# A decoder layer on one core: own semaphores for queries and folds, another order of folds and DMA issues in its attention stage

## The chip, the cores and the metric

One core of one Trainium2 chip runs the whole program. The metric is the device time of one execution in microseconds (us). Engines: PE is TensorE, DVE VectorE, ACT ScalarE, POOL GpSimd and SP SyncE, which here only issues DMAs.

## The reference

Input x is 4 x 512 x 512 in f32; b counts the 4 sequences. Each of three blocks normalizes its input and adds its result to it.

```python
# attention: 16 heads of 128, over low-rank latents
c_kv = lin(h, W_DKV)                    # 128 wide
k, v = lin(c_kv, W_UK), lin(c_kv, W_UV)
q = lin(lin(h, W_DQ), W_UQ)             # latent 384 wide
out = lin(softmax(q k^T / sqrt(128)) v, W_O)
# mixing: rows weighted by softmax((ctx Wq)(ctx Wk)^T), ctx 4 x 512 x 256
# experts: 8 of width 352, the 2 best of each token, and shared ones of width 704
```

## The kernel before

Every product is made of three float32r matmuls on a high and a low part of each operand (`mm3`, lines 294 to 298), so each operand is split: ACT copies the high part out of a PSUM bank, DVE (or, from SBUF, POOL) subtracts it for the low part.

**Folding.** Attention works on the latents. For each head the key and query weights are folded to one matrix m_sb ("M", 128 x 384), the value and output weights to n_sb ("N", 128 x 512) (`fold`, lines 1334 to 1341), read from the tile pack, which holds one head's weights. The work is cut into 64 *units*, u = 0 to 63: 16 heads times 4 sequences, in *visits* of two heads to a sequence. Eight units are a *lap*, with one pair of heads; a loop runs the laps in the middle (`laps`, lines 455 to 465). The next pair is folded in the last four units of a lap, one fold a unit at its end: M, N, M, N (`FOLDS`, line 61).

**A unit.** `iteration(u, lap)` exists for each engine and is cut in four quarters s. PE's (lines 1397 to 1447) makes in each quarter s:

- scores of unit u + 1: qT times ckvT into bank s mod 2;
- in quarters 0 and 2, the product Q of unit u + 2: m_sb times cqT, the query latents, into bank 4;
- in quarter 3, the fold into bank 2;
- one fourth of the product of pT and ckv of unit u - 2;
- output products of n_sb and mixT of earlier units, added to resid by DVE.

DVE takes the maximum of the scores (line 1070), ACT the exp into probs (818) with row sums. The probabilities are transposed by DMA and DVE: sixteen *moves* of 64 KB carry blocks of 32 partitions from probs to regroup (`move_quarter`, line 467): SP issues twelve (571 to 573), ACT four (825). DVE then transposes blocks of 32 x 32 within a partition (`turn_block`, 1058), ACT and POOL split the result to pT (809, 669). The inverse row sums go through DRAM to inv_row, on SP (577, 583). DVE scales the product by it to mix_f (1078), split to mixT by ACT (830) and POOL (676).

**Counters.** The splits of Q and of folds share three semaphores, att_product, att_high and att_split; `split_no` gives the count of each. Ahead of Q, PE waits thus:

```python
if fold_of(u - 1):
    pe.wait_ge(att_split, split_no("F", u - 1, lap))
elif q:
    pe.wait_ge(att_split, split_no("Q", q - 1, lap))
```

**DMAs around it.** Only two sequences' cqT fit in SBUF. In the projection stage SP stores cqT of each sequence to cq_dram (line 557, the *spill*), behind each spill fourteen zero fills of the buffer of sorted rows (559). ACT waits for all spills ahead of its first unit (846, 847), and loads cqT of a later visit after the split of Q in odd units (841). The layout of cq_dram gives each partition one piece of 12 KB. SP loads the heads' weights (`load_head`, 537): after the moves and stores of a unit, in units 0, 5 and 6 of a lap, waiting for the fold that read the old ones.

**The end of attention.** `laps` takes a table of what stands ahead of a unit. Ahead of unit 64 SP loads weights and context of the mixing stage (`mixing_loads`), and ACT, DVE (`mixing_weights`) and POOL (`ctx_low`) split them. `mixing` (366) gives the order of that stage for all engines.

## Time and profile before

| | |
|---|---|
| median of 3 runs | 1557.75 us (1556.46 to 1561.74) |
| profiled execution, its own time | 1556.53 us |
| its span, first to last instruction | 1554.9 us |
| mean granted clock of PE | 0.963 of full |
| DMA, mean over the span | 154 GB/s |

"Busy" is the time in which an engine executes. A wait is idle time of an engine and is put down to what ended it. The granted clock is 1.00 at 2.4 GHz and 0.50 at 1.2 GHz. For DMA issues the duration is that of the issue; the time to landing runs from the issue to the last completion.

### The profile page before, as it was taken

What the parts mean: (1) busy time and instruction counts of PE and PEld (TensorE: products, weight loads), DVE (VectorE), ACT (ScalarE), POOL (GpSimd) and SP (SyncE); (2) the same over time, 40 slices, a digit from 0 to 9 for tenths busy, and PEclk for the clock granted to TensorE, in tenths of its full rate; (3) what the DMA queues carried; (4) which work ended last, traced back from release to release, by engine and by line L of the source; (5) the groups of instructions that cost most, each with busy time, mean ns of one, the idle gap of its engine ahead of it and who ended that gap; (6) DMA issues with size and microseconds to landing.
All of it is one profiled execution on the core that took longest, in us unless ns stands there. A gap on an engine that the chain in (4) does not pass through costs nothing.

```text
span 1554.9 us, 23659 instructions
## 1 busy us (share of the span) xinstructions
PE 1391.9 (90%) x6662; PEld 1146.4 (74%) x6663; DVE 898.0 (58%) x1631; ACT 668.7 (43%) x1426; POOL 616.6 (40%) x521
## 2 busy tenths in 40 slices
PE   4877899898998989989899778889999999999996
PEld 4655677676766767767677556778899888889995
DVE  5625667676777767677677648755533322322554
ACT  2324545455554555555556434432323344444221
POOL 1104445454554555545545861111552222331332
PEclk9989999999999999999999988997999999999998
DMA  4997575766666575666755500012442433352453
GB/s 166 309 309 204 158 194 158 198 178 184 195 165 196 162 198 164 187 187 173 201 143 163 145 27 0 1 56 90 169 177 88 152 130 130 130 185 75 151 162 106
DMA packets 135967, 239.76 MB, mean 154 GB/s; under 512 B 33041, under 2 KB 61713, under 8 KB 130162
## 3 DMA queue, kind: packets, MB, share of 16 engines
q1 hardware_dynamic: 103906, 122.13, 28.5%
q10 hardware_dynamic: 21936, 74.47, 15.4%
q0 software_dynamic: 10080, 42.61, 7.9%
q8 instruction: 22, 0.36, 0.1%
q14 instruction: 23, 0.19, 0.0%
HBM read 120.49 MB, written 43.12 MB: 105 GB/s over the span
## 4 chain that ended last, share of the span: by engine, by line
PE 40%; DMA 14%; ACT 11%; DVE 11%; SPq 9%; issue 9%; ACTq 3%; POOL 2%; DVEq 1%; POOLq 0%
PE bank L296 12%; PE bank L298 11%; PE bank L297 11%; SPq L469 8%; DMA regroup<-probs 6%; DMA picked<-sorted_rows,choice_row 3%; DMA rows<-sorted_rows 3%; DVE negmax L1070 3%; ACT pT L765 3%; ACT probs L818 2%; ACT qT L836 2%; ACTq L469 1%; PE bank L1542 1%; ACT ew L765 1%; PE bank L1506 1%
## 5 line engine op out<-in xcount | busy, mean ns | idle before, releaser
L669 POOL TENSOR_TENSOR pT<-block_t,pT 128x512 fp32r<-128x512 f32 x256 | 328.7, 1289 | 288.1 <-ACT pT L765 288.1
L818 ACT ACTIVATE probs<-bank,negmax 128x512 f32<-128x512 f32 x256 | 176.0, 687 | 370.8 <-DVE negmax L1070 314.2
L1058 DVE STREAM_TRANSPOSE block_t<-regroup 128x512 f32<-128x512 f32 x256 | 179.3, 700 | 48.5 <-DMA regroup<-probs 46.4
L1070 DVE TENSOR_REDUCE negmax<-bank 128x1 f32<-128x512 f32 x256 | 173.5, 678 | 44.1 <-PE bank L298 43.5
L296 PE MATMUL bank<-ew,xT 128*128 128x352 f32 (+1 forms) x544 | 182.3, 335 | 1.8 <-DVE xT L1001 1.5
L298 PE MATMUL bank<-ew,xT 128*128 128x352 f32 (+1 forms) x544 | 176.5, 324 | 0.0
L297 PE MATMUL bank<-ew,xT 128*128 128x352 f32 (+1 forms) x544 | 176.1, 324 | 0.0
L765 ACT ACTIVATE pT<-block_t 128x512 fp32r<-128x512 f32 x256 | 158.6, 621 | 4.2 <-PE bank L298 2.9
L714 POOL TENSOR_TENSOR ew<-ew_raw,ew 128x1408 f32 (+5 forms) x29 | 65.4, 2278 | 192.9 <-ACT ew L765 192.8
L296 PE MATMUL bank<-ckvT,qT 128*128 128x512 f32 x256 | 107.5, 420 | 26.1 <-ACT probs L818 12.9
L676 POOL TENSOR_TENSOR mixT<-mix_f,mixT 128x512 fp32r<-128x512 f32 x64 | 82.7, 1292 | 112.9 <-ACT mixT L765 112.9
L296 PE MATMUL bank<-cqT,m_sb 128*128 128x512 f32 x192 | 81.3, 424 | 49.2 <-DVE n_sb L1001 30.1
L1089 DVE TENSOR_TENSOR resid<-resid,bank 128x512 f32<-128x512 f32 x128 | 85.9, 672 | 62.7 <-PE bank L298 62.7
L296 PE MATMUL bank<-pT,ckv 128*128 128x512 f32 x256 | 111.7, 436 | 10.3 <-POOL pT L669 10.1
L1287 DVE TENSOR_TENSOR hid<-silu_g,bank 128x352 f32<-128x352 f32 x68 | 35.4, 520 | 134.8 <-ACT silu_g L920 134.8
L296 PE MATMUL bank<-n_sb,mixT 128*128 (+1 forms) x256 | 104.1, 406 | 6.5 <-POOL mixT L676 5.1
L1004 DVE SCALAR_TENSOR_TENSOR qT<-bank,qb_now,qT 128x512 fp32r<-128x512 f32 x64 | 48.0, 751 | 102.1 <-ACT qT L836 102.1
L296 PEld LDWEIGHTS bank<-ew,xT 128*128 128x128 f32 x544 | 103.3, 190 | 4.2 <-DVE xT L1001 2.3
L297 PEld LDWEIGHTS bank<-ew,xT 128*128 128x128 f32 x544 | 103.6, 190 | 0.0
L297 PE MATMUL bank<-pT,ckv 128*128 128x512 f32 x256 | 103.0, 402 | 0.0
L298 PEld LDWEIGHTS bank<-ew,xT 128*128 128x128 f32 x544 | 103.0, 189 | 0.0
L298 PE MATMUL bank<-n_sb,mixT 128*128 (+1 forms) x256 | 102.7, 401 | 0.0
(199 smaller groups left out, 3107.3 us busy)
## 6 DMA issues: line engine op xcount, KB each, us to landing
regroup<-probs SPq DMA_DIRECT2D x768, 64.0 KB, 2.1
cqT<-cq_latents ACTq DMA_DIRECT2D x30, 1536.0 KB, 8.1
regroup<-probs ACTq DMA_DIRECT2D x256, 64.0 KB, 2.1
inv_row<-inverse_sums SPq DMA_DIRECT2D x64, 256.0 KB, 3.9
sorted_rows<-zero_rows SPq DMA_DIRECT2D x56, 256.0 KB, 4.1
ew_raw<-gate_up_w POOLq DMA_DIRECT2D x10, 1408.0 KB, 6.2
rows<-sorted_rows SPq DMA_DIRECT2D x36, 256.0 KB, 2.6
sorted_rows<-y_out ACTq DMA_DIRECT2D x36, 256.0 KB, 2.0
```

Source lines behind the costliest of these rows:

```text
L296: pe.matmul(acc, lhs[1], rhs[0], start=first, stop=False)
L297: pe.matmul(acc, lhs[0], rhs[1], start=False, stop=False)
L298: return pe.matmul(acc, lhs[0], rhs[0], start=False, stop=final)
L469: eng.dma_start(regroup[32 * a:32 * a + 32, slot, g], probs[32 * g:32 * g + 32, slot, a]).then_inc(regrouped[slot], 16)
L669: pool.tensor_tensor(pT[:, 1, j, :], block_t[:, j], f32(pT[:, 0, j, :]), ALU.subtract).then_inc(pt_low, 1)
L676: pool.tensor_tensor(mixT[:, x // 2 % 2, x % 2, 1, :], mix_f[:], f32(mixT[:, x // 2 % 2, x % 2, 0, :]), ALU.subtract).then_inc(mixT_low, 1)
L714: op = pool.tensor_tensor(ew[0:rws, pos % 2, 1, c0:c1], ew_raw[0:rws, c0:c1], f32(ew[0:rws, pos % 2, 0, c0:c1]), ALU.subtract)
L765: return act.activation(dst, src, ACT.Copy, scale=scale)
L818: act.activation(probs[:, (u + 1) % 2, :, s, :], bank[s % 2][:].rearrange("p (a k) -> p a k", a=G), ACT.Exp, bias=negmax[:, n % 8:n % 8 + ...
L1058: dve.transpose(block_t[:, j].rearrange("p (b r) -> p b r", r=32), regroup[:, w % 2].rearrange("p g t (j k) -> p (g t) j k", j=QT)[:, :, j ...
L1070: dve.tensor_reduce(negmax[:, n % 8:n % 8 + 1], bank[s % 2][:], AX.X, ALU.max, negate=True).then_inc(negmax_ready, 1)
L1089: dve.tensor_tensor(resid[:, t, :], resid[:, t, :], bank[6 + m % 2][:], ALU.add).then_inc(out_added, 1)
```

## The change

- Q has the counters q_product, q_high, q_low, a fold f_product, f_high, f_low. PE waits ahead of Q for the split of the Q before, and in units 6 and 7 of a lap also for the fold two units back. Folds come in the order M, M, N, N.
- SP issues eight of a unit's moves, ACT four, POOL four at the start of its unit, with a semaphore pool_moved of their own.
- POOL loads cqT, in even units, behind its moves. cq_dram is laid out so that load and spill consist of pieces of 2 KB. POOL, not ACT, waits for the spills.
- SP loads the heads' weights ahead of its moves, in units 0 (M, N), 5 (M) and 7 (N).
- The zero fills leave the projection stage; one is issued at the end of each of SP's units 0 to 55, from a zero tile of 2 KB a partition in place of 512 bytes.
- SP's loads for the mixing stage go ahead of unit 63, the other engines' work on them ahead of unit 65. In the first part of `mixing` the centering and turning of rows come ahead of the turning of probabilities.

```diff
-FOLDS = {4: ("M", 0), 5: ("N", 0), 6: ("M", 1), 7: ("N", 1)}
+FOLDS = {4: ("M", 0), 5: ("M", 1), 6: ("N", 0), 7: ("N", 1)}
-    cq_dram = nc.dram_tensor("cq_latents", [B, P, 2 * KQ * S], F32, kind="Internal").ap()
+    cq_dram = nc.dram_tensor("cq_latents", [B, 2 * KQ, P, S], F32, kind="Internal").ap()
-        zero_rows = sb("zero_rows", [P, P])
+        zero_rows = sb("zero_rows", [P, D])
...
+        def fold_no(u, lap):
+            return len(FOLDS) * (u // LAP + lap) + sum(f <= u % LAP for f in FOLDS)
...
             context(1)
+            for s in range(QT):
+                center3(0, s)
             invert(0, 0)
             invert(0, 1)
-            for s in range(2, QT):
-                score(0, s)
+            for s in range(QT):
+                rows3(0, s)
+                if s < 2:
+                    score(0, 2 + s)
             for s in range(2, QT):
                 invert(0, s)
-            turn(0, 0)
-            turn(0, 1)
             for s in range(QT):
-                center3(0, s)
-                if s < 2:
-                    turn(0, 2 + s)
-            for s in range(QT):
-                rows3(0, s)
+                turn(0, s)
                 stats3(1, s)
...
# SP
-                sp.dma_start(cq_dram[ORDER[b]], f32(cqT[:, b % 2])).then_inc(cq_spilled[b % 2], 16)
-                for i in range(FILL * (LAPS - 1) // B * b, FILL * (LAPS - 1) // B * (b + 1)):
-                    sp.dma_start(sorted_dram[i * P:(i + 1) * P, :].rearrange("p (k c) -> p k c", k=KD),
-                                 zero_rows[:].unsqueeze(1).to_broadcast([P, KD, P])).then_inc(zeroed, 16)
+                sp.dma_start(cq_dram[ORDER[b]].rearrange("k p s -> p k s"),
+                             f32(cqT[:, b % 2]).rearrange("p i k s -> p (i k) s")).then_inc(cq_spilled[b % 2], 16)
...
             def iteration(u, lap):
+                if 0 < u < UNITS - LAP and u % LAP in (0, 5, 7):
+                    h = 2 * (u // LAP + lap + 1)
+                    sp.wait_ge(f_low, fold_no(u - 1, lap))
+                    sp.sem_inc(head_loading, 1)
+                    for kind in {0: "MN", 5: "M", 7: "N"}[u % LAP]:
+                        load_head(kind, h + (u % LAP > 0))
                 if has(u):
...
-                    for d in range(1, G):
+                    for d in range(2):
                         for g in range(G):
-                            move_quarter(sp, slot, g, (g + d) % G)
+                            move_quarter(sp, slot, g, (g + d) % G, regrouped)
...
                 if 0 <= u < UNITS - LAP:
-                    if u and u % LAP == 0:
-                        for kind, f in (("M", u - 2), ("N", u - 1)):
-                            sp.wait_ge(att_split, split_no("F", f, lap))
-                            sp.sem_inc(head_loading, 1)
-                            load_head(kind, 2 * (u // LAP + lap + 1))
-                    if u % LAP in (5, 6):
-                        sp.wait_ge(att_split, split_no("F", u - 1, lap))
-                        sp.sem_inc(head_loading, 1)
-                        load_head(fold_of(u - 1)[0], 2 * (u // LAP + lap) + 3)
+                    sp.dma_start(sorted_dram[bass.ds((u + lap * LAP) * P, P), :], zero_rows[:]).then_inc(zeroed, 16)
...
-            laps(sp, iteration, {UNITS: mixing_loads})
+            laps(sp, iteration, {UNITS - 1: mixing_loads})
...
# POOL, ahead of its quarters
+                if has(u):
+                    pool.wait_ge(exp_done, QT * (u + 1) + lap * (QT * LAP))
+                    pool.sem_inc(moving, 1)
+                    hold(pool, blocks_turned, QT * (u - 1) + lap * (QT * LAP))
+                    pool.sem_inc(moving, 1)
+                    for g in range(G):
+                        move_quarter(pool, u % 2, g, (g + 3) % G, pool_moved)
+                q = u + 1
+                if has(q) and q % 2 and q // 2 + 2 < VISITS:
+                    visit = q // 2 + 2
+                    pool.wait_ge(q_product, q + 1 + lap * LAP)
+                    pool.sem_inc(moving, 1)
+                    pool.dma_start(f32(cqT[:, visit % 2]).rearrange("p i k s -> p (i k) s"),
+                                   cq_dram[visit % B].rearrange("k p s -> p k s")).then_inc(cq_loaded[visit % 2], 16)
...
+            for b in range(2):
+                pool.wait_ge(cq_spilled[b], 16 * B // 2)
+            laps(pool, iteration, {UNITS + 1: lambda: ctx_low(0), UNITS + 3: lambda: inverse_std(0)})
...
# ACT
-                            move_quarter(act, u % 2, g, g)
+                            move_quarter(act, u % 2, g, (g + 2) % G, regrouped)
...
-                        if q % 2 and q // 2 + 2 < VISITS:
-                            visit = q // 2 + 2
-                            act.dma_start(f32(cqT[:, visit % 2]), cq_dram[visit % B]).then_inc(cq_loaded[visit % 2], 16)
...
-            for b in range(2):
-                act.wait_ge(cq_spilled[b], 16 * B // 2)
...
# PE
-                            if fold_of(u - 1):
-                                pe.wait_ge(att_split, split_no("F", u - 1, lap))
-                            elif q:
-                                pe.wait_ge(att_split, split_no("Q", q - 1, lap))
+                            if q:
+                                pe.wait_ge(q_low, q + lap * LAP)
+                            if u % LAP in (6, 7) and fold_of(u):
+                                pe.wait_ge(f_low, fold_no(u - 2, lap))
```

## Rows read from the trace of the kernel before

**Rows 1.** The page: busy time, share of the span and instructions of each engine.

```profile
PE 1391.9 (90%) x6662; PEld 1146.4 (74%) x6663; DVE 898.0 (58%) x1631; ACT 668.7 (43%) x1426; POOL 616.6 (40%) x521
```

**Rows 2.** Windows, units of one lap: length, engines busy, clock, DMA share, GB/s.

```profile
514.00:524.50 10.50, 10.50 (x47) 8.49 (x46) 8.12 (x14) 6.32 (x15) 6.41 (x5) 1.00 0.65 183
524.50:537.10 12.60, 11.84 (x48) 8.46 (x48) 7.92 (x15) 6.22 (x15) 6.38 (x5) 1.00 0.65 181
...
561.10:574.80 13.70, 11.60 (x47) 8.76 (x47) 9.99 (x16) 6.78 (x15) 6.77 (x6) 1.00 0.73 197
...
600.90:613.50 12.60, 12.51 (x47) 10.03 (x48) 8.04 (x14) 6.05 (x14) 5.12 (x4) 0.86 0.60 165
```

**Rows 3.** Timeline of PE: an M fold, the next unit's begin, its N fold.

```profile
555.48 0.83 PE L1338 MATMUL bank<-pack 128*128 128x128 f32 x6
...
558.47 0.40 PE L296 MATMUL bank<-ckvT,qT 128*128 128x512 f32 x1
...
569.02 1.02 PE L1341 MATMUL bank<-pack 128*128 128x512 f32 x2
```

**Rows 4.** Waits, whole span: us in total, times, longest.

```profile
ACT probs L818 <- DMA regroup<-probs: 54.5, 16, 4.3
...
PE bank L296 <- DVE n_sb L1001: 30.1, 14, 2.2
...
PE bank L296 <- DVE m_sb L1001: 17.8, 14, 1.9
```

**Rows 5.** Timeline after an N fold: start, duration, engine, instruction.

```profile
571.97 0.39 PE L296 MATMUL bank<-ckvT,qT 128*128 128x512 f32 x1
...
574.23 0.68 DVE L1001 SCALAR_TENSOR_TENSOR n_sb<-bank,n_sb 128x512 f32 x1
...
574.96 0.50 PE L296 MATMUL bank<-cqT,m_sb 128*128 128x512 f32 x1 [2.13 <-DVE n_sb L1001]
```

**Rows 6.** Moves' issue durations and landings (ns, us), and the page's DMA issues.

```profile
L469 SPq DMA_DIRECT2D regroup<-probs x12: 513/589/837, 834.3 to 841.8; - x12
...
DMA to landing us min/median/max: 1.9/2.0/7.0
...
cqT<-cq_latents ACTq DMA_DIRECT2D x30, 1536.0 KB, 8.1
```

**Rows 7.** Windows, three units of the last lap.

```profile
835.00:865.00 30.00, 30.00 (x130) 24.22 (x129) 23.27 (x38) 18.25 (x41) 21.55 (x17) 1.00 0.50 124
```

**Rows 8.** POOL's own DMAs: direct ones (ns min/median/max), an indirect one.

```profile
L690 POOL DMA_DIRECT2D ew_raw<-gate_up_w x10: 547/550/739, 1030.8 to 1390.2; - x10
...
L693 POOL DMA_DIRECT2D ew_raw<-down_w x30: 526/536/577, 1031.5 to 1391.9; - x30
...
1109.51 0.96 POOL L736 DMA_INDIRECT sorted_rows<-xn,choice_row  x1 [0.30 <-issue]
```

**Rows 9.** Landing of head loads: all 32, and the one issued at 568.8.

```profile
DMA to landing us min/median/max: 2.8/3.9/10.3
...
DMA to landing us min/median/max: 8.6/8.6/8.6
```

**Rows 10.** Fills by line; chain and timeline of PE at the start of attention.

```profile
L559 SPq DMA_DIRECT2D sorted_rows<-zero_rows x56: 541/890/1856, 39.4 to 105.4; - x56
...
89.64 6.75 DMA cq_latents<-cqT
...
92.12 0.39 PE L298 MATMUL bank<-cqT,m_sb 128*128 128x512 f32 x1
97.98 0.80 PE L296 MATMUL bank<-ckvT,qT 128*128 128x512 f32 x1 [5.47 <-DVE qT L1004]
```

**Rows 11.** Windows and a wait at the end of attention.

```profile
883.00:914.00 31.00, 20.25 (x66) 14.98 (x67) 10.89 (x15) 7.56 (x12) 22.10 (x17) 0.80 0.28 77
914.00:943.00 29.00, 22.72 (x78) 16.73 (x78) 19.19 (x43) 11.63 (x22) 9.40 (x7) 0.68 0.05 19
...
PE bank L296 <- POOL pT L669: 10.1, 6, 5.7
```

More of the change, by code:

```diff
@@ L307, in decoder_kernel @@
         ALL = slice(None)
-        splits, count = {}, 0
-        for u in range(-2, END):
-            for kind, unit, here in (("Q", u + 2, True), ("F", u, u < UNITS - LAP and u % LAP in FOLDS)):
-                if here and 0 <= unit < UNITS:
-                    count += 1
-                    splits[kind, unit] = count
-        PER_LAP = LAP + len(FOLDS)
-        assert splits["Q", 2 * LAP] - splits["Q", LAP] == PER_LAP
-        def split_no(kind, unit, lap):
-            return splits[kind, unit] + PER_LAP * lap
+        def fold_no(u, lap):
+            return len(FOLDS) * (u // LAP + lap) + sum(f <= u % LAP for f in FOLDS)
         def has(unit):
@@ L465, in laps, with move_quarter @@
                 iteration(u, 0)
-        def move_quarter(eng, slot, g, a):
-            eng.dma_start(regroup[32 * a:32 * a + 32, slot, g], probs[32 * g:32 * g + 32, slot, a]).then_inc(regrouped[slot], 16)
+        MOVED = 16 * G * (G - 1)
+        def move_quarter(eng, slot, g, a, done):
+            eng.dma_start(regroup[32 * a:32 * a + 32, slot, g], probs[32 * g:32 * g + 32, slot, a]).then_inc(done[slot], 16)
         def pv_bank(v):
@@ L814, in iteration @@
                         if s == 0 and has(u - 1):
-                            act.wait_ge(regrouped[(u - 1) % 2], 16 * G * G * ((u - 1) // 2 + 1) + lap * (16 * G * G * LAP // 2))
+                            act.wait_ge(regrouped[(u - 1) % 2], MOVED * ((u - 1) // 2 + 1) + lap * (MOVED * LAP // 2))
+                            act.wait_ge(pool_moved[(u - 1) % 2], 16 * G * ((u - 1) // 2 + 1) + lap * (16 * G * LAP // 2))
                         act.wait_ge(negmax_ready, n + 1 + tiles)
@@ L905, in first_scores @@
                 exp_tile(0, 1)
-            laps(act, iteration, {UNITS: mixing_weights, UNITS + 2: lambda: project_part(0), UNITS + 3: first_scores})
+            laps(act, iteration, {UNITS + 1: mixing_weights, UNITS + 2: lambda: project_part(0), UNITS + 3: first_scores})
             mixing(ctx_part, project_part, exp_tile, scale_probs, turn_part, none, none, none, rows3_part, none, none, var4_act,
@@ L1055, in turn_block @@
                     if j == 0:
-                        dve.wait_ge(regrouped[w % 2], 16 * G * G * (w // 2 + 1) + lap * (16 * G * G * LAP // 2))
+                        dve.wait_ge(regrouped[w % 2], MOVED * (w // 2 + 1) + lap * (MOVED * LAP // 2))
+                        dve.wait_ge(pool_moved[w % 2], 16 * G * (w // 2 + 1) + lap * (16 * G * LAP // 2))
                     hold(dve, pt_low, QT * (w - 1) + j + 1 + tiles if w else 0)
@@ L1081, in iteration @@
                     if s == 2 and has(q):
-                        dve.wait_ge(att_high, split_no("Q", q, lap))
-                        low_bias(qT[:, q % 2, 1, :], bank[4][:], qb_now[:, q % 2:q % 2 + 1], qT[:, q % 2, 0, :]).then_inc(att_split, 1)
+                        dve.wait_ge(q_high, q + 1 + lap * LAP)
+                        low_bias(qT[:, q % 2, 1, :], bank[4][:], qb_now[:, q % 2:q % 2 + 1], qT[:, q % 2, 0, :]).then_inc(q_low, 1)
                     if outs_of(u, s):
@@ L1091, in iteration @@
                         kind, j = fold_of(u)
-                        dve.wait_ge(att_high, split_no("F", u, lap))
-                        fold_low_part(kind, 2 * (u // LAP + lap + 1) + j, j, (u // LAP + lap + 1) % 2, bank[2]).then_inc(att_split, 1)
+                        dve.wait_ge(f_high, fold_no(u, lap))
+                        fold_low_part(kind, 2 * (u // LAP + lap + 1) + j, j, (u // LAP + lap + 1) % 2, bank[2]).then_inc(f_low, 1)
                     if s == 1 and u == UNITS - LAP:
-                        dve.wait_ge(att_split, split_no("F", u - 1, 0))
+                        dve.wait_ge(f_low, fold_no(u - 1, 0))
                         dve.memset(ob_ones, 1.0).then_inc(ob_spread, 1)
@@ L1173, in first_scores @@
                 var3(0)
-            laps(dve, iteration, {UNITS: mixing_weights, UNITS + 2: lambda: project_low(0), UNITS + 3: first_scores})
+            laps(dve, iteration, {UNITS + 1: mixing_weights, UNITS + 2: lambda: project_low(0), UNITS + 3: first_scores})
             mixing(none, project_low, score_max, invert3, turn_low, stats3, var3, center3, rows3_low, none, add, var4,
@@ L1401, in iteration @@
                 if has(u + 1):
-                    pe.wait_ge(att_split, split_no("Q", u + 1, lap))
+                    pe.wait_ge(q_low, u + 2 + lap * LAP)
                 for s in range(QT):
@@ L1425, in iteration @@
                         if fold_of(u - 1):
-                            pe.wait_ge(att_split, split_no("F", u - 1, lap))
+                            pe.wait_ge(f_low, fold_no(u - 1, lap))
                         pe.wait_ge(pack_loaded[kind], 16 * h + 16)
-                        fold(kind, h, bank[2]).then_inc(att_product, 1)
+                        fold(kind, h, bank[2]).then_inc(f_product, 1)
                     if s == 3 and u == UNITS - LAP:
```

18 lines of the change are left out of this document (10 added, 8 removed).

## The prediction, as written before the changed kernel was run

> **What bounds the kernel now.** I began with the page's totals [rows 1]: PE is busy for 90% of the span and no other engine comes near, so time can only be won where PE waits or runs at half clock. Cut into slices, the attention stage (about 90 to 900 us) is the part where PE has holes; the expert stage after 1100 us runs nearly without them, and the change does not touch it.
>
> So I cut one lap, eight units from 514.0 to 613.5 us, at its unit borders [rows 2]. A unit with no fold and no late data takes 10.5 us, and PE is busy for all of it: this is the floor, 45 matmuls (12 scores, 9 for Q, 12 for PV, 12 for the output). The lap takes 99.5. A fold adds 0.83 of PE time [rows 3], so the floor of a lap is 8 x 10.5 + 4 x 0.83 = 87.3, and 12.2 us of a lap are stalls.
>
> Who causes them stands in the table of waits [rows 4]. PE waits 30.1 + 17.8 = 47.9 us for n_sb and m_sb, 14 times each, once for each of the 28 folds of seven laps, so 6.8 us a lap. The timeline shows why [rows 5]: the matmul that waits reads cqT and m_sb, not n_sb. Q and folds share one counter, and PE's wait ahead of the next Q demands the count after the fold, which DVE finishes (its last step starts at 574.23 and takes 0.68) when PE has long run dry (since 572.4). Unit 600.9 to 613.5 has clock 0.86 [rows 2]: after the wait the granted clock is at its lower level (1.2 of 2.4 GHz) for a while, 12.6 x 0.14 = 1.8 us. Together 8.6 of the 12.2.
>
> The other 3.6 come in even units, e.g. 524.5 to 537.1: ACT waits for regroup, 54.5 us in 16 times [rows 4]. SP issues 12 moves a unit, 0.59 us each, so 7.1 us before the last is out [rows 6]. A move lands 2.0 us later, but one that meets the 1.5 MB load of cqT lands after 7.0 [rows 6].
>
> The last laps show what is left without both: no fold, no cqT load, PE busy 30.00 of 30.00 [rows 7]. DVE is busy 23.27 there and ACT 18.25, so with these instructions neither sets the pace.
>
> **The change, part by part.**
>
> 1. *Own counters and the order M M N N.* PE waits ahead of Q only for the last Q's split, and for a fold made two units earlier. The 47.9 us go, and the clock falls behind them with them: 8.6 a lap. Late next would be DVE: the unit from 561.1, with an N fold, has 9.99 busy of the 11.3 that PE needs (10.5 + 0.83) [rows 2], and two N folds now follow each other. It fits, with 1.3 us to spare. If it didn't, scores would wait for the exp behind DVE's maximum.
>
> 2. *Regrouping on three queues.* SP goes from 12 moves to 8 and is through after 4.7 us, ACT keeps 4, POOL gets 4. What a move costs on POOL isn't in the trace. Nearest are its own direct DMAs: 0.54 or 0.55 us each, for 96 or 128 rows of 2 to 11 KB [rows 8]. The far end is an indirect one, 0.96 and 0.30 ahead of it, 1.26 together; the near end is nothing at all, had POOL's engine been idle then anyway. I take 0.55, since kind and size are nearest: 2.2 us a unit.
>
> 3. *cqT load on POOL in 2 KB pieces.* 30 issues leave ACT. On POOL, the lower bound is one issue at 0.55; the upper is six times that, 3.3, were each of the six pieces a row charged as one issue. I take 1.1. POOL's own work in a unit is 6.41 [rows 2], so an even unit has 6.4 + 2.2 + 1.1 = 9.7 of 10.5. Queued behind these issues are the subtractions for pT block 3 and mixT; PE needs pT block 3 in the last quarter of its unit, some 8 us in, while POOL reaches it after about 1.6 (the previous block) + 3.3 = 5 us and ends it at 6.3. Cover: 1.7 us, gone when the issues cost over 5. The load now comes early in the even unit and is read two units later, 21 us, against 8 for landing, so nothing waits for it. SP's late moves still meet it, but in another ring and among 2 KB pieces, so they shouldn't wait behind 12 KB ones. These two edits take most of the 3.6 a lap.
>
> 4. *Head loads ahead of SP's moves* (units 0, 5, 7 of a lap). SP waits there for DVE's fold, about 2.9 us after PE has begun the unit (574.91 against 571.97) [rows 5], and then issues one load or two. Its eight moves then end 8 to 9 us in instead of today's 7.1; landed at 11, they are still ahead of ACT's first exp of the next unit, some 12 us in (10.5, then the scores and DVE's maximum). The load lands 3.9 later in the median [rows 9], 6.8 us in. PE's fold needs it 8.3 us in (558.47 to 569.02, less the 2.3 that it lost waiting) [rows 3]: 1.5 us of cover. Today one of these loads meets the cqT load and lands after 8.6 [rows 9].
>
> 5. *Zero fill, one a unit.* 56 fills leave the queue ahead of attention, each 0.89 on SP [rows 10], and stand at the end of SP's units, which have become 2.4 us shorter. Their 256 KB add a sixth of a cqT load to a unit, hidden while regroup has slack. The larger memset on POOL ends long before the first row statistics: nothing.
>
> 6. *Start of attention.* The last cqT spill is issued behind 14 fills and lands at 96.4; ACT's first qT waits for it, and PE for ACT until 97.98, though PE had that Q ready at 92.5 and the two steps between take 1.5 [rows 10]. After the change nobody but POOL waits for spills: 4 us, and 2 more for the low clock after PE's long hole. The pipeline then fills with SP sending 12 moves a unit; with 8, I take 4 us. Sum 10; bounds 4 and 14.
>
> 7. *End of attention.* From 883 to 914 PE is busy 20.25 of 31.00 at clock 0.80 [rows 11]. POOL stands in front of the last pT blocks waiting for a context load that SP queued behind 24 moves, and PE waits for POOL 10.1 us, once for 5.7. The loads go out a unit earlier and POOL's, ACT's and DVE's work on them comes a unit later. I take 8; bounds 3 and 12.
>
> 8. *New order in the mixing prologue.* The same instructions. Bounds 3 us lost and 4 won (PE has 6.28 idle of 29.00 there [rows 11]); I take 1.
>
> **Sum.** Seven laps x 12.2 = 85. I leave 2.5 a lap, one clock fall (1.8) and 0.7 of new waits around parts 3 and 4, so 68. With 10, 8 and 1 that is 87. The profiled execution took 1556.5 (span 1554.9), so 1470; the median of the runs lies 1.2 above it: **1471 us**. With nothing left over and the upper bounds: 85 + 14 + 12 + 4 = 115, so 1443.
>
> The Trainium skill, "DMA: Bandwidth & Descriptors", section "Issuing engines are not separate DMA queues", says that queues of different engines share the same 16 DMA engines and that spreading over them saves only issue time. By that, part 3 wins nothing from a third queue; it is the second rival below. No row here has three queues at work together.
>
> **The rivals.**
>
> *POOL becomes the bound.* If each issue costs as an indirect one does, 1.26 [rows 8], a unit is 6.4 + 4 x 1.26 + 0.6 = 12.1 on POOL and a lap 97, 2.5 less than now: 1557.7 - 18 (seven laps) - 19 (parts 6 to 8) = 1521. For it: POOL's issues are charged to the engine that also computes, unlike ACT's. Against: the rows of 0.55. Chance 0.09. The Trainium skill, "SBUF — State Buffer", section "Who interferes with whom", has descriptor writing on GpSimd blocked while DVE uses both ports; by its list DVE's few two-port operations in a lap are not enough for this. No run here shows that.
>
> *The DMA engines are the bound.* They are busy for 0.65 of a fold-free unit of 10.5 [rows 2]; fills and smaller pieces raise that. If regroup stays as late as now, the 3.6 a lap stay: 1471 + 7 x 3.6 - 7 x 0.7 = 1491. Chance 0.14. The collision is seen; whether piece size cures it isn't.
>
> *Head loads come late.* If PE waits 2 us in units 5 and 7, each with a clock fall of 1.8: 7 x 7.6 = 53, less the 17 that I left over: 1507. Chance 0.10.
>
> *Slower: POOL's issues cost more than all that is won.* Were each of the six pieces an indirect issue, a unit would be 6.4 + 5.0 + 3.8 = 15.2, and 62 units x (15.2 - 12.4) = 174 lost against 19 won: 1713. It decides from 6.3 us of issues a unit on (12.4 + 0.3 - 6.4). Every direct DMA of POOL in the trace speaks against it. Chance 0.04.
>
> *It doesn't do what it says*: the wait on the last Q's split could come as late as the fold's did. That split runs before DVE's last maximum and transpose of the unit, over 2 us ahead of PE's need. Chance 0.02, half of it near no change and half about 1540.
>
> **The numbers.** The forecast itself has 0.61 (1443 to 1485). 1446 to 1520 leaves out the luckiest end and most of the POOL rivals. A measurement of this kernel can tell about 0.3%, 5 us, from no change. Faster 0.95, same 0.01, slower 0.04.
>
> **What would show it.** Right: no PE wait on n_sb or m_sb; fold units near 11.3, others 10.5, a lap of 88 to 90; Q's first split at about 94 rather than 98; no POOL wait of 5 us near 890. Wrong: POOL busy over 10 in even units and PE waiting for pT or mixT from POOL; ACT or DVE waiting for regroup more than 10 us in all; PE waiting for pack in units 5 and 7; a lap over 93.

## The result, and the profile after

The changed kernel takes **1508.2 us** in the median of 4 runs (1507.6 to 1510.2) where the kernel before took 1557.1 beside it: ratio **0.969, 95% interval 0.9656 to 0.9723**. That is 48.9 us faster; 86 were forecast. The profiled execution took 1510.2, its span is 1508.5.

The page's busy time by engine answers to [rows 1]:

```profile
PE 1376.2 (91%) x6662; PEld 1139.3 (76%) x6663; DVE 904.7 (60%) x1631; ACT 667.2 (44%) x1426; POOL 765.1 (51%) x807
```

PE's work is the same, POOL has 148 us more than before. No PE wait on n_sb or m_sb is left, against 47.9 us in [rows 4]. Waits for regroup are left (engine and line, what it waited for: us in total, times, longest):

```profile
ACT probs L827 <- DMA regroup<-probs: 46.4, 14, 5.7
...
DVE block_t L1062 <- DMA regroup<-probs: 38.4, 13, 5.2
```

ACT had 16 such waits before and has 14 now. Where they fall shows in one lap cut as in [rows 2] (length, then busy PE, PEld, DVE, ACT, POOL, clock, DMA share, GB/s). The borders of both cuts are the moments at which DVE takes the reciprocals of a unit's row sums, which is some time after PE has begun the unit:

```profile
473.20:483.00 9.80, 8.85 (x36) 6.12 (x35) 7.76 (x14) 5.96 (x14) 6.77 (x7) 1.00 0.87 255
483.00:496.90 13.90, 11.28 (x47) 8.23 (x46) 7.89 (x15) 6.19 (x15) 8.29 (x9) 1.00 0.70 200
496.90:507.00 10.10, 10.10 (x45) 8.17 (x44) 8.03 (x15) 6.32 (x15) 9.15 (x10) 1.00 0.78 222
...
540.40:553.30 12.90, 12.90 (x55) 10.10 (x54) 10.09 (x17) 6.78 (x15) 10.72 (x14) 1.00 0.82 243
...
sum 92.50, PE 88.93 PEld 69.62 DVE 68.92 ACT 51.64 POOL 69.75; mean PE 11.12 PEld 8.70 DVE 8.62 ACT 6.45 POOL 8.72
```

The lap takes 92.5 us, 99.5 before, 88 to 90 forecast. The six laps from unit 8 to unit 56 take 558.8 us, 93.1 each, where they took 595.2, 99.2 each. Six of its units have PE busy from border to border, the one from 540.4 with an N fold too (12.9; an N fold costs more PE time than the 0.83 of an M fold, which I had taken for both). Most of the loss stands in one place: the second unit of the lap is 13.9 long where 10.1 would do, and PE idles 2.62 there. The other five units in its place, 8 apart, take 13.3 to 15.8. Each of the six follows a unit in which SP sends two head loads ahead of its moves. SP's timeline there:

```profile
473.55 0.86 SPq L534 DMA_DIRECT2D pack<-heads_w  x2
474.70 6.35 SPq L464 DMA_DIRECT2D regroup<-probs  x8
```

POOL's timeline in the same unit:

```profile
472.06 1.97 POOL L464 DMA_DIRECT2D regroup<-probs  x4
474.03 0.88 POOL L675 DMA_DIRECT2D cqT<-cq_latents  x1
```

and the transfers issued from 472 to 483, with the median time from issue to landing in the last column:

```profile
cqT<-cq_latents POOLq DMA_DIRECT2D x1, 1536.0 KB, 12.9
regroup<-probs SPq DMA_DIRECT2D x8, 64.0 KB, 7.3
...
regroup<-probs POOLq DMA_DIRECT2D x4, 64.0 KB, 2.0
...
regroup<-probs ACTq DMA_DIRECT2D x4, 64.0 KB, 8.0
```

POOL sends its moves at 472.06 and they land after 2.0. SP waits for the last fold's split, sends the head loads, and reaches its first move at 474.70, behind the cqT load of 474.03. Its moves land after 7.3, and ACT's four, which also go out behind the load, after 8.0. In the next unit ACT and DVE wait for them:

```profile
487.99 0.69 ACT L827 ACTIVATE probs<-bank,negmax 128x512 f32<-128x512 f32 x1 [4.77 <-DMA regroup<-probs]
488.01 0.71 DVE L1062 STREAM_TRANSPOSE block_t<-regroup 128x512 f32<-128x512 f32 x1 [4.28 <-DMA regroup<-probs]
```

The stretches after the last lap answer to [rows 11]:

```profile
815.90:833.00 17.10, 11.98 (x47) 8.14 (x45) 10.99 (x20) 8.52 (x19) 17.07 (x20) 0.98 0.83 208
833.00:864.00 31.00, 21.93 (x76) 15.80 (x76) 19.50 (x17) 7.57 (x12) 24.89 (x20) 0.89 0.14 39
864.00:893.00 29.00, 17.30 (x62) 12.56 (x63) 17.32 (x31) 9.63 (x19) 9.86 (x7) 0.74 0.05 18
```

POOL is busy for 17.07 of 17.10 us and then for 24.89 of 31.00, and later PE has 17.30 busy of 29.00 at a granted clock of 0.74. From the beginning of unit 62 (815.9) to the end it is 692.6 us; before it was 689.5 (from 865.4). So the end gained nothing. Of the signs that the prediction named for being wrong, two are met: ACT and DVE wait for regroup more than 10 us in all, and a lap takes over 93 in the mean of six.

### The profile page after: what moved, and what is told of

It is laid out like the page before. It is cut to its first block, busy times and chain, and to the rows that moved or that the text cites. A ratio compares the mean times of both kernels' runs of the same rounds, so it can differ in the third digit from the quotient of the medians.

```text
span 1508.5 us, 23970 instructions
## 1 busy us (share of the span) xinstructions
PE 1376.2 (91%) x6662; PEld 1139.3 (76%) x6663; DVE 904.7 (60%) x1631; ACT 667.2 (44%) x1426; POOL 765.1 (51%) x807
## 4 chain that ended last, share of the span: by engine, by line
PE 24%; DMA 8%; DVE 6%; POOL 6%; ACT 5%; issue 4%; ACTq 1%; SPq 0%; DVEq 0%; POOLq 0%
PE bank L299 7%; PE bank L301 6%; PE bank L300 6%; DMA picked<-sorted_rows,choice_row 4%; DMA rows<-sorted_rows 3%; POOL pT L660 2%; PE bank L1546 1%; ACT ew L773 1%; DVE xn L989 1%; PE bank L1510 1%; PE bank L1563 1%; POOL resid L692 1%; POOL picked L763 1%; DVE xnT L1004 1%; DMA regroup<-probs 1%
## 5 line engine op out<-in xcount | busy, mean ns | idle before, releaser
L464 POOL DMA_DIRECT2D regroup<-probs x256 | 127.2, 503 | 29.9 <-ACT probs L827 25.4
L299 PE MATMUL bank<-pT,ckv 128*128 128x512 f32 x256 | 110.1, 430 | 10.7 <-POOL pT L660 10.7
L1093 DVE TENSOR_TENSOR resid<-resid,bank 128x512 f32<-128x512 f32 x128 | 85.5, 668 | 52.7 <-PE bank L301 52.5
L299 PE MATMUL bank<-n_sb,mixT 128*128 (+1 forms) x256 | 104.0, 406 | 7.4 <-POOL mixT L682 6.0
L301 PE MATMUL bank<-n_sb,mixT 128*128 (+1 forms) x256 | 102.4, 400 | 0.0
L300 PE MATMUL bank<-n_sb,mixT 128*128 (+1 forms) x256 | 102.2, 399 | 0.0
```

The source lines that it names most:

```text
L299: pe.matmul(acc, lhs[1], rhs[0], start=first, stop=False)
L300: pe.matmul(acc, lhs[0], rhs[1], start=False, stop=False)
L301: return pe.matmul(acc, lhs[0], rhs[0], start=False, stop=final)
L464: eng.dma_start(regroup[32 * a:32 * a + 32, slot, g], probs[32 * g:32 * g + 32, slot, a]).then_inc(done[slot], 16)
L1093: dve.tensor_tensor(resid[:, t, :], resid[:, t, :], bank[6 + m % 2][:], ALU.add).then_inc(out_added, 1)
```

## The experiments

Every kernel was timed in 5 rounds beside the kernel before, on chips on which that one took 1562 to 1564. I therefore compare ratios; a difference of two is certain to about 0.004, some 6 us. Times inside a profile are those of one execution. They can be compared within a stage, while the stretch from unit 62 to the end differs by up to 8 us between profiles with the same order of work there (681.1 to 689.7). "Changed" is the changed kernel with 0.969. A lap is read from the profile, from unit 32 to unit 40. The times expected of the first four were written for a chip with 1557, those of the others for one with 1562.

**Part 1 alone** (on the kernel before: `FOLDS` in the order M M N N, `q_*` and `f_*` counters; the two single head loads follow the folds' order and go ahead of the moves, the pair stays behind).

```diff
-FOLDS = {4: ("M", 0), 5: ("N", 0), 6: ("M", 1), 7: ("N", 1)}
+FOLDS = {4: ("M", 0), 5: ("M", 1), 6: ("N", 0), 7: ("N", 1)}
...
-                    pe.wait_ge(att_split, split_no("Q", u + 1, lap))
+                    pe.wait_ge(q_low, u + 2 + lap * LAP)
```

> The kernel before with part 1 alone: own counters for queries and folds, folds ordered M M N N (the head load of each fold goes with its order, the pair for unit 4 and 6 of the next lap stays behind SP's moves, everything else as before). Theory A, the fold waits were 8.6 us a lap by themselves and part 1 alone takes them: about 1557 - 60 + up to 15 for waits on regroup that now come later = 1500 to 1512, and no PE wait on m_sb or n_sb. Theory B, the fold waits hid late moves, and with 12 moves on SP and a cqT load on ACT the time turns into waits for regroup: 1525 to 1540, with ACT waiting for regroup over 80 us. If part 1 gives nothing by itself: 1555.

Measured 1541.3, ratio 0.9859 (0.9836 to 0.9882): 22 us, theory B. The fold waits are gone, and the waits for regroup have more than doubled, from 54.5 in 16 times [rows 4]:

```profile
ACT probs L814 <- DMA regroup<-probs: 123.8, 30, 5.4
...
DVE block_t L1053 <- DMA regroup<-probs: 86.9, 31, 4.3
```

A fold wait and a late move had stood in the same time. Taking one away uncovers the other. In the profile the six laps from unit 8 on take 588.6 against 595.2, so only 1.1 us a lap are gained. Where the rest of the 22 stands the profiles don't settle: they have 6.5 of it behind unit 62, less than that stretch varies by.

**Third queue back to SP**, in the changed kernel.

```diff
-                    for d in range(2):
+                    for d in (0, 1, 3):
                         for g in range(G):
...
-                        move_quarter(pool, u % 2, g, (g + 3) % G, pool_moved)
```

> The changed kernel with POOL's four moves a unit put back on SP (12 there, 4 on ACT); cqT load still on POOL. Theory A, the third queue is what gets the moves out in time: SP is through 2.4 us later in each unit, and behind the head loads even later, so each unit 1 of a lap loses 2 to 4 us and other units some tenths: 1520 to 1535. Rival, the queues share the DMA engines and the third queue gives nothing: 1504 to 1511, with the end of attention (815 to 860 us), where POOL was the busiest engine, 2 to 5 us shorter.

Measured 1515.5, ratio 0.9705 (0.9675 to 0.9735) against 0.969: no difference in the time, as the rival had it. But the profile shows two differences that cancel. Up to the beginning of unit 62 the kernel with twelve moves on SP is the slower one: its six laps take 567.1 us against 558.8, and 1.7 more are lost behind them. From there on it is 8.0 us faster (684.6 against 692.6): the last output product of attention starts 52.7 us after unit 62 begins, and 59.2 in the changed kernel, where POOL also issues moves. So 6.5 of the 8.0 stand there. The third queue pays in the laps even here, and by these two profiles costs nearly as much at the end. Its full worth shows once the head loads are out of its way, in the run before the last one.

**Head loads behind the moves** in unit 0 of a lap.

```diff
-                if 0 < u < UNITS - LAP and u % LAP in (0, 5, 7):
+                if 0 < u < UNITS - LAP and u % LAP in (5, 7):
...
+                if 0 < u < UNITS - LAP and u % LAP == 0:
+                    sp.wait_ge(f_low, fold_no(u - 1, lap))
+                    sp.sem_inc(head_loading, 1)
+                    for kind in "MN":
+                        load_head(kind, 2 * (u // LAP + lap + 1))
```

> The changed kernel with the two head loads of unit 0 of a lap put behind SP's moves, as before; those of units 5 and 7 stay ahead. Theory A, the 3.5 us that unit 1 of each lap loses come from SP's two head loads and POOL's cqT load ahead of its moves: unit 1 of a lap 13.9 -> 10.6 to 11.5, seven laps, 1484 to 1492, ACT's wait for regroup from 46 us to under 20. Theory B, the load of the DMA engines with the cqT load makes the moves late whatever the order: 1505 to 1510. Theory C, the loads behind the moves hit the next unit's moves instead: 1508 to 1520.

Measured 1485.1, ratio 0.9512 (0.9488 to 0.9537): 28 us gained, theory A, and a little more than it gave. Windows of the lap's first two units and the sum of all eight:

```profile
460.50:470.50 10.00, 8.80 (x36) 6.07 (x35) 7.73 (x14) 5.92 (x14) 6.76 (x7) 1.00 0.91 268
470.50:480.60 10.10, 10.10 (x45) 8.18 (x44) 8.11 (x14) 6.22 (x15) 8.34 (x9) 1.00 0.74 239
...
sum 89.30, PE 88.10 PEld 69.83 DVE 69.24 ACT 51.77 POOL 69.80; mean PE 11.01 PEld 8.73 DVE 8.66 ACT 6.47 POOL 8.73
```

The second unit takes 10.1 and the lap 89.3. In the profile the six laps take 537.0 against 558.8: 22 of the 28 us stand in these six units. SP's timeline in the first unit:

```profile
457.70 4.98 SPq L464 DMA_DIRECT2D regroup<-probs  x8
...
464.43 0.96 SPq L534 DMA_DIRECT2D pack<-heads_w  x2
```

POOL's timeline there:

```profile
459.36 1.97 POOL L464 DMA_DIRECT2D regroup<-probs  x4
461.33 0.88 POOL L679 DMA_DIRECT2D cqT<-cq_latents  x1
```

and the landing of SP's and ACT's moves, in the last column of the page of transfers:

```profile
regroup<-probs SPq DMA_DIRECT2D x8, 64.0 KB, 2.3
...
regroup<-probs ACTq DMA_DIRECT2D x4, 64.0 KB, 7.1
```

The cqT load is the same and goes out at the same place on POOL. But SP's moves now start 3.6 us ahead of it instead of 0.7 behind, and land after 2.3 instead of 7.3. ACT's four still go out behind the load and take 7.1. They do little harm, since ACT has issued the last by 464.4: the exp that needs them waits 0.82 us. So here a move must be ahead of the load, or early enough to bear 7 us. The DMA share is no lower than before (0.91 and 0.74 in these two units, against 0.87 and 0.70), so the load of the DMA engines was not the bound.

**End and prologue as before** (parts 7 and 8 undone).

```diff
-            laps(sp, iteration, {UNITS - 1: mixing_loads})
+            laps(sp, iteration, {UNITS: mixing_loads})
...
-            for s in range(QT):
-                center3(0, s)
             invert(0, 0)
             invert(0, 1)
+            for s in range(2, QT):
+                score(0, s)
...
+            turn(0, 0)
+            turn(0, 1)
+            for s in range(QT):
+                center3(0, s)
```

> The changed kernel with the end of attention and the order of the mixing prologue as before (parts 7 and 8 undone). Theory A, these two edits lose time here, since DVE's subtraction for qkw (7.95 us for one of 0.69) and its centring ran beside POOL's adds and moves: 1495 to 1504, and the subtraction back under 1.5 us. Theory B, the stretch from 815 to 860 us is bound by POOL's added moves, whatever the order: 1505 to 1510. Theory C, the edits gained 3 to 9 us as forecast and POOL's moves lost more: 1511 to 1517.

Measured 1495.8, ratio 0.9582 (0.9556 to 0.9608): 17 us better than the changed kernel, theory A and a little more. The profile gives 9.5 of it to the time after unit 62, and some 3 to unit 59, which was late in the changed kernel's profile but in none of the others with three queues. The subtraction took 0.88. Whether it was the cause wasn't settled by this; the run that gives it to POOL, below, speaks against it.

**Both** of these edits together.

> The changed kernel with the head loads of unit 0 behind SP's moves, the end of attention as before and the mixing prologue in its old order: both gains so far together. If they are independent, the ratio is 0.9512 x 0.9582 / 0.969 = 0.9406, 1466 to 1473. If the gain of the restored end came only from units that ran late for other reasons (unit 59 took 13.5 in the changed kernel and 10.5 in both other runs), it is nearer 1478 to 1484.

Measured 1477.6, ratio 0.9453 (0.9423 to 0.9482): between the two cases, 0.0059 better than with the head loads alone. This kernel is the base of the later runs.

**Prologue alone as before**, head loads behind the moves.

> The changed kernel with the head loads of unit 0 behind SP's moves and only the mixing prologue in its old order; the loads and the work at the end of attention stay where the change put them. Theory A, the new prologue order (part 8) is what costs 8 us between unit 62 and the router: 1468 to 1476. Theory B, the later work of ACT, DVE and POOL at the end of attention (part 7) costs it: 1480 to 1487.

Measured 1479.6, ratio 0.9461 (0.9431 to 0.9491). The time lies between the two theories. It has nearly all of the 0.0059, so it is part 8 that costs, about 8 us, and part 7 gains nothing beside three queues that these runs can tell. PE's timeline where the prologue begins, first with the new order (head loads behind, else as changed):

```profile
858.31 1.09 PE L1488 MATMUL bank<-ident,xn 128*128 128x128 f32 x4 [3.39 <-DVE xnT L1008]
860.93 1.09 PE L1488 MATMUL bank<-ident,xn 128*128 128x128 f32 x4 [1.53 <-DVE xnT L1008]
863.55 1.94 PE L1495 MATMUL bank<-ident,probs 128*128 128x128 f32 x8 [1.53 <-DVE xnT L1008]
```

and with the old one:

```profile
857.59 1.94 PE L1497 MATMUL bank<-ident,probs 128*128 128x128 f32 x8 [3.20 <-DVE pT L1010]
860.18 2.14 PE L1490 MATMUL bank<-ident,xn 128*128 128x128 f32 x8 [0.65 <-DVE pT L1010]
862.77 2.28 PE L1490 MATMUL bank<-ident,xn 128*128 128x128 f32 x8 [0.45 <-DVE xnT L1010]
```

In the new order each block of transposes of xn waits 1.5 us or more for DVE to have split the one before it. In the old order scores and transposes of probs stand between, and PE has eight matmuls at a time. The two kernels are 5.2 us apart, counted from unit 62, at the first of the mixing products. The other profiles say the same: from the last output product of attention to the first mixing product it is 24.0 to 24.8 us in the five with the new order and 18.2 to 19.2 in the nine with the old one. That is some 5.5 us of the 8; where the others are lost is not shown.

**Latents in one piece of 12 KB**, still issued by POOL, head loads behind the moves.

```diff
-    cq_dram = nc.dram_tensor("cq_latents", [B, 2 * KQ, P, S], F32, kind="Internal").ap()
+    cq_dram = nc.dram_tensor("cq_latents", [B, P, 2 * KQ * S], F32, kind="Internal").ap()
```

> The changed kernel with the head loads of unit 0 behind SP's moves, and the latents spilled and loaded as rows of 12 KB in one piece, as before, still issued by POOL. Theory A, moves wait behind large packets, so piece size is what part 3 gains: even units lose 1 to 3 us each as in the kernel before, ACT waits for regroup over 50 us again, 1500 to 1530. Theory B, only the queue and the time of the load matter: 1482 to 1489.

Measured 1485.2, ratio 0.9509 (0.9481 to 0.9537) against 0.9512. With three queues piece size makes no difference that can be measured, and theory A falls. ACT does wait more for regroup, 29.5 us against 13.2, but the six laps take 538.3 against 537.0. With twelve moves on SP the size was not tested.

**The subtraction for qkw on POOL**, head loads behind the moves.

```diff
+                pool.wait_ge(mixw_high, 1)
+                pool.tensor_tensor(qkw[:, 1, :, :], qkw_raw[:], f32(qkw[:, 0, :, :]), ALU.subtract).then_inc(mixw_high, 1)
...
-                dve.wait_ge(mixw_high, 1)
-                low(qkw[:, 1, :, :], qkw_raw[:], qkw[:, 0, :, :]).then_inc(mixw_high, 1)
```

> The changed kernel with the head loads of unit 0 behind SP's moves and the subtraction for qkw (two operands in SBUF) done by POOL instead of DVE; POOL's costs 1.3 us. Theory A, DVE's 7 us there are a wait for POOL's back-to-back subtractions, which holds up mix_f and, through it, the last output matmuls: DVE's mix_f follows its neighbour within 1 us and the end comes 3 to 7 us earlier, 1478 to 1482. Rival, that lateness is covered by POOL, which bounds this stretch anyway and gets 1.3 us more: 1484 to 1488.

Measured 1484.5, ratio 0.9502 (0.9472 to 0.9532) against 0.9512: the long wait on DVE (last section) is real and costs nothing that can be measured. Theory A falls.

**Zero fills back in the projection stage**, on the base of 0.9453.

> The kernel with the head loads of unit 0 behind SP's moves and the end and prologue as before (0.9453 of the kernel before), with the zero fills put back into the projection stage. Parts 5 and 6: POOL alone waits for the latents' spill now, and the first Q doesn't. Theory A, moving the fills is worth what unit 0 and unit 4 start earlier in the changed kernel than in the one with part 1 alone (4.8 and 4.6 us), since SP's 14 fills hold up the spills and its first moves: 4 to 7 us lost, 1481 to 1486. Theory B, with nobody but POOL waiting for a spill, the place of the fills is free and the units get shorter DMA queues: 0 to 3 us won, 1474 to 1478.

Measured 1481.9, ratio 0.9487 (0.9463 to 0.9511): some 5 us lost, though the intervals overlap. The first Q is not later (unit 0 begins at 104.8, in the base at 105.2), but unit 1 takes 18.1 instead of 12.3, since SP's first moves go out behind 14 fills. SP's timeline (`L557` are the fills, `L466` the moves):

```profile
92.55 16.34 SPq L557 DMA_DIRECT2D sorted_rows<-zero_rows  x14
109.42 6.28 SPq L466 DMA_DIRECT2D regroup<-probs  x8
```

ACT waits there up to 10.3 us for regroup. From unit 8 to unit 56 the kernels take 537.2 and 537.8: one fill in each unit costs nothing.

**cqT load back on ACT**, 12 KB, same base; ACT waits for the spills again.

> The same base (0.9453), with the cqT load back on ACT in rows of 12 KB and the wait for the spills with it. Theory A, part 3 gains since on ACT the load went out in the middle of the even unit and SP's and ACT's moves of the next unit met it: ACT waits for regroup over 50 us, even units 12 rather than 10.3, 1500 to 1520. Theory B, with the head loads behind the moves, and moves on three queues, the load has time on any queue: 1475 to 1482; the start loses some 4 us in either case, as ACT's first qT waits for a spill again only if the fills were ahead of it, which they aren't.

Measured 1481.4, ratio 0.9463 (0.9439 to 0.9488) against 0.9453: theory B. ACT does wait for the spill ahead of its first qT, until 94.88:

```profile
94.88 0.69 ACT L840 ACTIVATE qT<-bank,qb_now 128x512 fp32r<-128x512 f32 x1 [5.47 <-DMA cq_latents<-cqT]
```

In the run with part 1 alone, with 14 fills ahead of the spill, it was 97.59. But there the spill was also issued later, at 92.23 instead of 89.73, and took as long to land (5.3 us against 5.1): the fills ahead of it hardly delayed it. The projection stage ran at different granted clocks in the two profiles of this comparison (1.00 from 78 to 93 us, 0.89 in the base), so the start must be counted from PE's first Q, here and in the base:

```profile
90.41 0.47 PE L299 MATMUL bank<-cqT,m_sb 128*128 128x512 f32 x1 [1.34 <-DVE ckv L1036]
...
93.15 0.47 PE L299 MATMUL bank<-cqT,m_sb 128*128 128x512 f32 x1 [1.33 <-DVE ckv L1042]
```

From there unit 0 begins 15.4 us later in this kernel and 12.1 later in the base, so the wait for the spill costs 3.3. But unit 1 takes 9.3 instead of 12.3, and at unit 4 only 0.3 are left. The loss that I wrote of is real at unit 0 and gone four units later.

**Third queue back to SP once more**, same base.

> The same base (0.9453), with POOL's four moves back on SP (12 there, 4 on ACT). Theory A, the third queue pays once the head loads are out of the way: SP's last move is out 2.4 us later, units with a cqT load lose 1 to 2.5 us, 1487 to 1515. Theory B, as in the changed kernel itself (0.9705 against 0.969), it gives and takes the same: 1473 to 1482, with POOL free at the end of attention (PE's waits for pT there from 10 us to under 5).

Measured 1503.3, ratio 0.9613 (0.9587 to 0.9639): 25 us lost, theory A. Two units that follow one with a cqT load (10.1 and 10.46 in the base), and the sum of the lap (89.7 in the base):

```profile
484.10:495.20 11.10, 10.75 (x47) 8.40 (x46) 7.89 (x14) 6.20 (x15) 6.38 (x5) 1.00 0.78 222
...
505.30:517.90 12.60, 11.39 (x48) 8.63 (x48) 7.93 (x15) 6.22 (x15) 6.39 (x5) 1.00 0.74 204
...
sum 91.90, PE 89.14 PEld 69.42 DVE 68.42 ACT 51.44 POOL 54.30; mean PE 11.14 PEld 8.68 DVE 8.55 ACT 6.43 POOL 6.79
```

SP's twelve issues take 8.0 us from 495.04 on and meet the cqT load of 496.77; the twelve land after 6.7 in the median, against 2.9 for eight in the same unit of the base.

**No third queue for the last four units**, same base.

```diff
-                    for d in range(2):
+                    for d in (0, 1) if u < TAIL else (0, 1, 3):
...
-                if has(u):
+                if has(u) and u < TAIL:
                     pool.wait_ge(exp_done, QT * (u + 1) + lap * (QT * LAP))
```

> The kernel with the head loads of unit 0 behind SP's moves and the end and prologue as before (0.9453), with the third queue used where it pays and not at the end: for the last four units SP issues 12 moves again and POOL none (no head load or cqT load is left there). Theory A, POOL is the bound from about 815 us of the changed kernel on, and its four moves and their waits are part of it: PE's waits for pT and mixT there fall by 3 to 6 us, 0.941 to 0.943 of the kernel before, 1470 to 1475. Rival, POOL's adds and subtractions alone fill this stretch, or SP's later moves cost as much: 0.944 to 0.948, 1475 to 1482.

Measured 1475.6, ratio 0.9443 (0.9417 to 0.9469) against 0.9453: no difference, the rival. With mixing loads and their work where they were before, POOL's moves are not what fills the end: the last output product of attention starts 57.7 us after unit 62 begins, 56.5 in the base. With the changed kernel's own places they are, as the first run without the third queue shows (52.7 against 59.2). The two together, those places and twelve moves on SP in the last units, were not tried with the old prologue.

## Why the prediction was right in sign and 37 us too hopeful

The kernel is faster, and 1508.2 lies inside the range of 1446 to 1520, but 37 us above the forecast of 1471 and outside the stretch of 1443 to 1485 that I had called likeliest. It lies next to the 1507 of the rival *Head loads come late*. That is chance: its mechanism, PE waiting for pack in units 5 and 7, did not occur. The account in ratios times 1557: part 1 gives 22 us (0.9859). Parts 2 and 3 on top, and POOL in place of ACT waiting for the spills, give 58 (0.9487, the run with the fills put back). The fills' move gives 5 (0.9453). The sum is 85, and the forecast was 86. The changed kernel has 49 of it, since its head loads take 28 back and its prologue 8.

*Step 1* was right in mechanism, and wrong in size: I took 8.6 us a lap, 60 in all, and alone it gives 22, of which the profile shows 1.1 a lap. *Steps 2 and 3* were to take most of 3.6 a lap, 25 us, and take 58. I had added two waits that covered each other. The sum of the two steps, 85 against 80 measured, was nearly right for that reason, while its two terms were not. The profiles agree: of 595.2 us for six laps, part 1 takes 6.6 and parts 2 and 3 take 51.4, 9.7 a lap together of the 12.2 that I had called stalls.

Of these two, the third queue matters. POOL's moves cost 0.50 each and the cqT load 0.88, as taken (0.55 and 1.1). With three queues the load may go out on ACT or on POOL and in 2 or 12 KB (0.9463, 0.9453; 0.9509, 0.9512). With twelve moves on SP step 3 does matter: part 1 alone is at 0.9859, and with the load on POOL and the fills in the units it is at 0.9613, of which the fills account for 0.0034 if they count alike. That leaves 33 us for step 3 without step 2, and the six laps, 588.6 and 555.8 us, are 33 apart too. Whether its queue, its earlier time or its small pieces do it no run separates. With three queues my reason, small pieces among which the moves don't wait, was wrong. What counts there is whether the moves are out ahead of the load.

*Step 4* is the one that failed. It said that SP's eight moves "end 8 to 9 us in", land at 11, and are "ahead of ACT's first exp of the next unit". I had counted from PE's first score product of the unit, and here that is

```profile
469.20 0.40 PE L299 MATMUL bank<-ckvT,qT 128*128 128x512 f32 x1
```

From there the fold's split was done 4.1 us in instead of 2.9, SP's first move went out 5.5 in, and the eight took 6.35 instead of 4.7. They were out 11.9 us in (481.05) and landed up to 7 later, so that ACT's exp stood at 18.8, though it could have started at 14.0. So the issue was 3 us later than I had summed up, which with a landing of 2.3 would have been nearly covered, and the landing was 5 us longer. I gave them a landing of 2 us although the row with 7.0 for moves that meet the cqT load was on my list [rows 6], and although the same edit moved them behind that load. I looked at each queue by itself and not at the order across queues. The rival for this step looked at units 5 and 7, where nothing was late; PE never waited for a pack.

*Step 5* cost nothing in the units, as said, and gained about 5 us at the first of them, where attention starts. *Step 6* promised 10. PE's wait for the first qT fell from 5.47 [rows 10] to 1.62. Unit 4 begins at 146.0 against 148.8 before, but the projection stage ran at a lower granted clock in the changed kernel's profile: 0.89 against 0.96 from 78 to 93 us. Counted from PE's first Q, unit 4 begins 5.6 us earlier (53.0 against 58.6). The reason was not the one I gave. With the wait for the spill put back, 0.3 us are lost by unit 4; with twelve moves on SP, 2.4; with the fills put back, 6.4. So the gain comes from SP's first moves, which no longer stand behind 14 fills. The wait for the spill, from which I had expected 4 us and 2 more for the clock, gives next to nothing.

*Step 7* gained nothing (0.9461 against 0.9453 for the old place, the profiles 3 us apart in PE's time). POOL no longer waits for a context load, but it has adds, subtractions and that subtraction of 2.34 us to do in any order: in the base with everything in its old place the windows read

```profile
793.10:811.00 17.90, 12.67 (x51) 8.74 (x50) 11.70 (x20) 8.53 (x19) 17.87 (x20) 1.00 0.62 166
```

POOL is busy for 17.87 of 17.90. I took the wait of 10.1 us for the cost, when behind it was a full engine, and step 2 filled it further. Without POOL's moves the step does work: with twelve on SP and step 7 in place the last output product of attention starts 52.7 us after unit 62 begins, against 57.2 to 58.5 in the three kernels with twelve on SP and the old places. That is one profile, and some 5 us that step 2 took away. *Step 8* had bounds of 3 us lost and 4 won, and lost 8, as far as ratios tell: I counted PE's idle time as room for the new order, and didn't follow which split each block of transposes waits for.

*The rivals.* POOL as the bound of the laps: no, it has 6.8 to 10.7 of each unit. DMA engines as the bound: no, the lap of 89.3 runs at the same share. What it foretold, waits for regroup that stay, came true by another mechanism, the order of issue. The Trainium skill, "DMA: Bandwidth & Descriptors", section "Issuing engines are not separate DMA queues", says that several queues save only the time of issue. The trace agrees, and here that time decides: 8.0 us of issues on SP or 5, and on one side of the cqT load or the other, is 25 us of the kernel.

## What to carry to other kernels

Where transfers of several queues share the DMA engines, write down the order in which they go out across all queues, and price each landing by the transfer issued just ahead of it anywhere. Small urgent transfers go ahead of a big one, and a wait in front of them on their own queue undoes this. Two causes of waiting that fall in the same time don't add: price one edit with the other undone. An edit that looks free can be dear: loads put first in their queue took back 28 us, a third of what the other parts had won. The kernel with these loads, the end and the prologue as before, 0.9453, beats both kernels of this case. And two equal times don't show that an edit does nothing: look whether one stage lost what another won.

## What the runs showed of the hardware that I had not expected

DVE's subtraction for qkw reads two operands in SBUF. Before, it took 0.69 us. In the changed kernel it took 7.95, and DVE's next work began only then:

```profile
845.28 7.95 DVE L1004 SCALAR_TENSOR_TENSOR qkw<-qkw_raw,qkw 128x512 fp32r<-128x512 f32 x1
853.15 1.06 DVE L1082 TENSOR_TENSOR mix_f<-bank,inv_row 128x512 f32<-128x512 f32 x1
```

POOL's timeline beside it:

```profile
844.14 1.30 POOL L692 TENSOR_TENSOR resid<-resid,pack 128x512 f32<-128x512 f32 x1
845.40 2.50 POOL L660 TENSOR_TENSOR pT<-block_t,pT 128x512 fp32r<-128x512 f32 x2
847.87 1.28 POOL L692 TENSOR_TENSOR resid<-resid,pack 128x512 f32<-128x512 f32 x1
849.11 2.34 POOL L704 TENSOR_TENSOR ctxT<-ctx_raw,ctxT 128x1024 fp32r<-128x1024 f32 x1
851.42 1.25 POOL L660 TENSOR_TENSOR pT<-block_t,pT 128x512 fp32r<-128x512 f32 x1
854.95 1.28 POOL L682 TENSOR_TENSOR mixT<-mix_f,mixT 128x512 fp32r<-128x512 f32 x1 [2.27 <-ACT mixT L773]
```

Its start is recorded at 845.28, so its operands were there. It ends 0.56 us after POOL's last operation of an unbroken row (852.67), which leaves room for its own work and no more. Of twelve profiles of the changed kernel and its variants with this operation on DVE, seven have it at 5.76 to 7.96 us. In the two in which it took 0.71 and 0.88 it got in between two of POOL's, and a pair of these took 2.99 instead of 2.50. In the three with 0.69, POOL did no computing beside it. The Trainium skill, "SBUF — State Buffer", section "Who interferes with whom", says that a DVE instruction with two SBUF inputs contends with a GpSimd one that reads SBUF. The Trainium skill, "SBUF — State Buffer", section "Summary: rules for kernel authors", says that the second one to issue blocks until the first is done. The trace agrees with the block. But DVE didn't get its turn after the one instruction that had come first; by its times it waited through five more.

The granted clock of the projection stage, in which PE's work is the same in all kernels, differed from one profile to the next: from 78 to 93 us it is 0.96 in the kernel before, 0.89 in the changed one, and 1.00 in the run with the end and prologue as before, which shares its projection stage with the changed kernel. PE's first Q starts at 90.97 there and at 93.05 in the changed kernel. Such a difference in a single profile is not the edit's.
